# Empty places of the sorted edge lists get row numbers beyond the tables, and the gathers carry a bound

**Profile.** The page is one execution under the profiler, slowest core; times in us unless marked ns, Lnnn a source line. Parts: engine busy times, 40 slices in busy tenths (PEclk is TensorE's granted clock), DMA queues, the critical chain, the costliest instruction groups (busy, mean ns, idle before and its releaser), DMA issues.

```text
span 20796.1 us, 136060 instructions
## 1 busy us (share of the span) xinstructions
PE 10022.1 (48%) x41175; PEld 7082.1 (34%) x41176; DVE 6156.4 (30%) x10058; ACT 2648.5 (13%) x4406; POOL 13336.0 (64%) x13147
## 2 busy tenths in 40 slices
PE   5304444444457756444444444444443444439644
PEld 2203333333323335333333333333332333334333
DVE  8401111111257755222222222222222222236422
ACT  0001000000035542000100011000100110100000
POOL 5876666676776683666666666666666666650365
PEclk8655555555578858555555555555555555559755
DMA  1111121211233313212121121211212112126412
GB/s 32 9 17 46 46 40 46 45 43 47 31 70 86 84 17 101 55 46 45 46 45 50 46 46 46 48 46 46 46 46 48 46 46 46 46 37 269 154 46 45
DMA packets 590589, 1145.29 MB, mean 55 GB/s; under 512 B 255704, under 2 KB 322912, under 8 KB 564311
## 3 DMA queue, kind: packets, MB, share of 16 engines
q0 software_dynamic: 420480, 761.05, 17.6%
q1 hardware_dynamic: 165955, 375.59, 5.1%
q10 hardware_dynamic: 3600, 1.51, 0.0%
HBM read 827.39 MB, written 308.00 MB: 55 GB/s over the span
## 4 chain that ended last, share of the span: by engine, by line
POOL 28%; another core or an unknown queue 25%; issue 18%; PE 13%; DVE 7%; DMA 4%; ACT 4%; ACTq 0%; DVEq 0%; POOLq 0%; SPq 0%
POOL rows L434 22%; PE ps L1052 6%; POOL list_f L418 5%; ACT work L492 3%; PE ps L1147 3%; DVE onehot L726 2%; DMA rows<-table,rows_F 2%; DVE rows L740 1%; POOL list_r L418 1%; DMA rows<-table,rows_R 1%; PE ps L1098 1%; PE ps L1058 1%; PE ps L1117 1%; DVE ADM L819 0%
## 5 line engine op out<-in xcount | busy, mean ns | idle before, releaser
L1052 PE MATMUL ps<-rows,onehot 128*128 128x128 f32 (+1 forms) x22880 | 5264.7, 402 | 7560.2 <-DVE rows L740 4416.7
L434 POOL DMA_INDIRECT rows<-table,rows_F x6160 | 6003.4, 975 | 3317.8 <-issue 1774.1
L1052 PEld LDWEIGHTS ps<-rows,onehot 128*128 128x128 f32 x22880 | 4611.0, 296 | 8687.2 <-issue 7319.1
L434 POOL DMA_INDIRECT rows<-table,rows_R x3520 | 3413.3, 970 | 1644.5 <-issue 1002.0
L492 ACT COPY work<-ps 128x1188 f32 x1430 | 1641.8, 1148 | 16024.2 <-remote 8332.4
L726 DVE TENSOR_TENSOR onehot<-iota,list_F 128x512 f32<-128x512 f32 x1980 | 1283.7, 690 | 5628.4 <-ACT work L492 3586.4
L1041 PE MATMUL ps<-naught 128*128 128x396 bf16 x4290 | 1571.7, 500 | 1530.3 <-issue 1529.3
L434 POOL DMA_INDIRECT rows<-rel_table,rows_F x880 | 850.5, 966 | 1262.2 <-DMA rel_table<-list_R 855.4
L418 POOL DMA_INDIRECT list_f<-list_F,work x850 | 1064.6, 1253 | 401.4 <-issue 258.7
L418 POOL DMA_INDIRECT list_r<-list_R,rows_R x850 | 1098.9, 1293 | 259.0 <-issue 259.0
L445 POOL DMA_INDIRECT rows<-gat_table,rows_F x880 | 904.7, 1028 | 488.8 <-issue 246.4
(11 more groups left out here) (196 smaller groups left out, 5730.5 us busy)
## 6 DMA issues: line engine op xcount, KB each, us to landing
rel_table<-list_R SPq DMA_DIRECT2D x196, 1024.0 KB, 3.9
rows<-table,rows_F POOLq DMA_INDIRECT x6160
gat_rows<-rows SPq DMA_DIRECT2D x220, 264.0 KB
rows<-gat_rows SPq DMA_DIRECT2D x220, 264.0 KB
rows<-table,rows_R POOLq DMA_INDIRECT x3520
rows<-gat_table,rows_F POOLq DMA_INDIRECT x880
rows<-rel_table,rows_F POOLq DMA_INDIRECT x880
list_f<-list_F,work POOLq DMA_INDIRECT x850
```

Source lines behind the costliest of these rows:

```text
L434: pool.indirect_dma_start(out=rows[:, t % UNROLL, 0:FEAT], out_offset=None, in_=from_table, in_offset=bass.IndirectOffsetOnAxis(ap=rows_of ...
L1052: ins = mm(into, onehot[:, s, :], rows[:, s, 0:width], start=False, stop=True, skip_group_check=True)
```

**Starting point.**

| | before |
|---|---|
| time, median of 3 runs | 20,819.28 us (20,809.42 to 20,827.15) |
| profiled execution, its own time | 20,797.85 us |
| its span | 20,796.1 us |
| GpSimd (POOL) busy | 13,336.0 us, 64% |
| TensorE matmul (PE) busy | 10,022.1 us, 48% |
| VectorE (DVE) busy | 6,156.4 us, 30% |
| ScalarE (ACT) busy | 2,648.5 us, 13% |
| chain that ended last: POOL | 28% |
| chain that ended last: a queue or core that is not known | 25% |
| chain that ended last: issue | 18% |
| HBM read, written | 827.39 MB, 308.00 MB |

**Reference program.**

```python
# L0: three times
msg_sum = segment_sum(h[src], dst, num_segments=N_NODES)
# L1: attention with 4 heads
alpha = leaky_relu(alpha_src[row] + alpha_dst[col], 0.2)
amax = segment_max(alpha, col, num_segments=n)
ex = exp(alpha - amax[col])
out = segment_sum(xt[row] * (ex / (denom[col] + 1e-16))[..., None], col, num_segments=n)
# L2: four times, over the edges and the reversed edges
k = segment_sum(y[src3] * e3, dst3, num_segments=N)
# L3: 64 kinds of edges, a weight for each
h_all = einsum('ni,rio->nro', x, W_rel)
agg = segment_sum(h_all[src, etypes] * norm, dst, num_segments=n)
```

**Change tried.** Empty places of both lists get 8192 as word 0 and 8192 × 64 as word 1; the tables have 49 × 128 = 6,272 rows, and 64 times as many by kind of edge. Every gather names the last row of its table as its bound and lets numbers beyond it pass without an error. A place beyond the bound leaves its row of the buffer as it was, so the buffer is cleared once at the start, and the exponent of the attention share is held at 0 or below by one more VectorE instruction.

```diff
+NO_ROW = 8192
+assert NO_ROW >= ROWS
...
 # gathers()
                         pool.indirect_dma_start(out=rows[:, t % UNROLL, 0:FEAT], out_offset=None, in_=from_table,
-                                                in_offset=bass.IndirectOffsetOnAxis(ap=rows_of_list[key][:, t:t + 1], axis=0)
+                                                in_offset=bass.IndirectOffsetOnAxis(ap=rows_of_list[key][:, t:t + 1], axis=0),
+                                                bounds_check=from_table.shape[0] - 1, oob_is_err=False
                                                 ).then_inc(quad_landed[name][q % QRING], 16)
...
 # peak_gathers()
-                                                in_offset=bass.IndirectOffsetOnAxis(ap=rows_of_list["F"][:, t:t + 1], axis=0)
+                                                in_offset=bass.IndirectOffsetOnAxis(ap=rows_of_list["F"][:, t:t + 1], axis=0),
+                                                bounds_check=ROWS - 1, oob_is_err=False
                                                 ).then_inc(peak_landed[q % QRING], 16)
...
             for key in "FR":
                 st(v.memset(lists[key][:, :, :], 0.0))
+                st(v.memset(lists[key][:, :, 0], float(NO_ROW)), False)
+                st(v.memset(lists[key][:, :, 1], float(NO_ROW * RELS)), False)
                 v.memset(lists[key][:, :, 2], -1.0).then_inc(pads_ready, 1)
...
             dve.wait_ge(list_loaded, 16)
+
+            st(v.memset(rows[:, :, 0:FEAT], 0.0), False)
             st(v.tensor_copy(rows_of_list["F"][:, :], lists["F"][:, :, 1]))
...
 # exponents(), once per body of the share pass
-                v.tensor_tensor(alpha16[:, 1, :, :], alpha16[:, 1, :, :], adm16[:, :, HEADS:], ALU.subtract).then_inc(shares_raw, 1)
+                st(v.tensor_tensor(alpha16[:, 1, :, :], alpha16[:, 1, :, :], adm16[:, :, HEADS:], ALU.subtract))
+
+                v.tensor_scalar(alpha16[:, 1, :, :], alpha16[:, 1, :, :], 0.0, None, ALU.min).then_inc(shares_raw, 1)
...
-                st.enter(i, 4, 1)
+                st.enter(i, 5, 1)
```

**Effect.** The kernel now needs 0.9% more time.

The kernel after the change takes 21,004.63 us (median of 7 runs, 20,984.17 to 21,034.56) against 20,822.29 us for the kernel before beside it (8 runs): 182 us more, a ratio of 1.009 with a 95% interval of 1.0078 to 1.0101. The profiled execution has a span of 21,000.8 us.

A forecast was written before the change was run, and what follows sets the result against it. The prediction took GpSimd's issuing of gathers to bound the list passes. From 20,819 us it took 60 us for shorter gaps and added 12 us of VectorE work: about 20,770 us, 8 times in 10 between 20,480 and 21,420 us.

The forecast's parts named there:

- 60 us off for shorter gaps: In the thirteen list passes: GpSimd works through empty places at nearly full cost, a small part of its gaps goes, minus 60 us.
- 12 us on for added VectorE work: Share pass and start: one small VectorE step per body, about 10 us, plus clearing the row buffer once, about 2 us.
- GpSimd sets the pace in the passes: Thirteen list passes: 880 gathers × 1.25 us is 1,100 us of issuing each, 14,300 of 20,796 us, with 1,502 us gaps on top.
- Empty places cost GpSimd nearly full, and leaving out their transfers is worth little: Gathers of both lists: the change removes transfers, not gathers; 5.7% of places are empty, expected gain 60 us.
- Moving fewer bytes on engines that are mostly idle is worth almost nothing: DMA engines: copying takes just 17.6% of their time, so moving 5.7% fewer bytes gains almost nothing.
- The further VectorE step costs 10 us: Share pass: one small VectorE step per body, 55 times about 0.2 us with its wait, about 10 us.
- The way to the other side: All 11,440 gathers: the bound makes each dearer to issue, 0.05 us more being 570 us, so 21,390 us; slower 0.38.

**Why the prediction was wrong.**

The prediction was 20,770 us, slightly faster; measured were 21,005 us, 0.9% slower, within the range but on the other side. Its sum was 60 us off for shorter gaps and 12 us on for added VectorE work, and had no term for the bound on the gathers. That is the step that failed: with the bound alone, all places still fetched and no VectorE step, the kernel took 20,985 us, 181 us more than the kernel before beside it.

**The main cause.** With the bound given as a number, the program puts it into a register ahead of each of the 11,440 gathers. At every fourth gather it is then this move, and not the gather, that waits for TensorE, and the gather starts 0.755 us after the release in place of 0.259 us (medians). GpSimd has some 30 waits of over 1 us in each of the twelve passes that wait for TensorE. 359 × 0.50 us = 178 us is an estimate of what the later restarts cost, if all of it is passed on; the passes got back 193 us when the register was set once per pass.

The runs show it in the kernel's time. With the register set once per pass the kernel took 20,813 us, as before the change (ratio 1.0003), with the bound still tested in every gather and the empty places still left out. With a quarter of the moves, all ahead of the gather that waits, it took 20,964 us; with as many moves one gather later, 20,861 us. In the passes these two differ by 102 us, where 327 waits × 0.50 us would be 162 us, so not every delay is passed on in full. Of the rest of the loss, some 40 us are gaps of 2 us inside groups of four gathers, which are there with every kernel that has moves in the loop and whose cause is open.

Where the time goes shows in the traces: the sequencer of GpSimd takes up the gather only behind the move: once released, the move is followed by the next gather's move 0.514 us later (median) and the gather's start 0.731 us later. The Trainium skill ("Perfetto Trace Analysis", sections "Sequencer-only Instruction (DRAIN, etc)" and "DMA Instruction — SWDGE (GPSIMD)") has a DMA that GpSimd issues wait for its semaphore in a queue, already decoded, while an instruction that only the sequencer executes holds the sequencer during its wait, so that the next is decoded after it. The traces agree, with 0.259 us for a gather that waits itself and 0.755 us for one behind a move that waits.

**"GpSimd sets the pace in the passes": this step failed too.** The prediction read 1.25 us from gather to gather as what bounds a pass (880 gathers), with gaps of about 4.2 us on top; 415 such gaps in 1,502 us are 3.6 us on average. The bound adds 53 ns to each gather, 606 us in all, and with the register set once per pass the thirteen passes together took 22 us more than before. The gaps put down to an unknown releaser gave the rest back: 1,502 us before, 808 us then. So GpSimd's working time has slack in it. A pass is held by the loop of gather, scaling, products and store together, as far as these numbers tell; a later restart after a wait does lengthen it. What in the loop makes TensorE's releases come late every 24 to 28 gathers was not found; it isn't the bytes, since with 98% of them left out 754 us of such gaps stay.

**"Empty places cost GpSimd nearly full, and leaving out their transfers is worth little": right, and by luck close in size.** A gather takes 0.997 us whether 6% or nearly all of its places are left out. The prediction took 60 us off for shorter gaps in the passes. By difference the gain is 64 us, give or take some 50: the bound alone costs 181 us, the VectorE step alone 65 us, the whole 182 us. But it does not lie in the gaps of the passes, which together took 16,659 us with the bound and all places fetched and 16,695 us after the change. It lies behind their ends: outside the passes and the share pass (the one stretch in which the attention shares are worked out) the kernels that fetch everything spend 3,195 to 3,209 us, and those that leave places out 3,140 to 3,158 us, and with nearly nothing fetched it is no less (3,140 us). "Moving fewer bytes on engines that are mostly idle is worth almost nothing" was read from the mean share of 17.6%. In the last 30 us of one pass that share was 87% before and 2% after: there all places are empty, each fetched the same row 0, and at the ends of passes a packet took 685 to 811 ns on average, where it took 130 ns in the middle of one. The stretches behind six passes got 54 us shorter with these transfers gone. That it is the one row that made them slow was not tested by naming different rows.

**"The further VectorE step costs 10 us": mis-sized.** It was priced by its own duration, 55 × 0.2 us. Alone it made the kernel 65 us slower (ratio 1.003). In its profiled execution the share pass was 50 us longer, as its body grew from 8.03 to 8.99 us. The step takes 0.20 us; with it, a release by TensorE to VectorE comes some 0.8 us later, and why is open.

**The way to the other side was named, with the right size per gather and the wrong account.** It said that 0.05 us more per gather would cost 570 us, by a test per row or one more instruction. The gather itself takes 0.053 us more and the kernel loses nearly no time by it; the further instruction takes 0.029 us, costs nothing in a run of gathers, and makes most of the loss. The cost was laid on all gathers, 570 us, and it fell mainly on those that wait: 181 us.

**What to carry to other kernels.**

Look at what a new argument of a DMA adds to the instruction stream, and keep anything that only the sequencer executes from standing between a wait and the instruction that must start after it: set the register once, ahead of the loop, or one gather later. A price per instruction times its count can be far off in either direction: 606 us of longer gathers cost nearly nothing, and 11 us of VectorE steps cost 65 us. Ask first what ends the gaps of its engine. A mean share of the DMA engines over the whole span says nothing of the ends of the stages, where a few transfers can be what is waited for. A small step in a loop of engines that wait for each other is to be priced by the length of the body with and without it, not by its own duration.

**What the runs showed of the hardware.**

- A gather of 128 rows of 512 bytes took 0.944 us of GpSimd without a bound and 0.997 us with one, whether all places were in range or nearly none. Places left out still made packets: 420,480 in all cases, for 761.05, 718.74 and 15.44 MB.
- A bound given as a number became a register move of 29 ns ahead of each gather; a bound of 0 made none.
- The start of a gather after a wait came 0.259 us behind TensorE's update if the gather itself waited, and 0.755 us behind it if a register move ahead of it did (medians); the move itself started 0.024 us behind it.
- The 11,440 moves brought 88 more packets of instructions in queue q14 (235 to 323). With moves in the loop, 2,873 or 11,440 of them, 17 to 23 gaps of about 2 us came up between gathers that wait for nothing, at steps of 104 gathers; without them there were none.
- At the ends of passes, where every place named row 0, a packet of the gathers took 685 to 811 ns on average, against 130 ns in the middle of a pass; with the places left out it took 12 ns.
